# Scan levels as two full-width VectorE operations instead of four half-width ones

**Profile.** One profiled execution on the slowest core, in us unless ns is written; L12 is line 12 of the kernel. 1 busy time (PEld: TensorE's weight loads), 2 busy tenths in 40 slices (PEclk: granted clock), 3 DMA queues, 4 the chain that ended last, 5 costly groups with the idle time before them and its releaser, 6 DMA issues.

```text
span 217.1 us, 4420 instructions; the slowest of 8 cores (212.1 to 217.1 us)
## 1 busy us (share of the span) xinstructions
PE 197.1 (91%) x1524; PEld 180.5 (83%) x1524; DVE 170.8 (79%) x533; ACT 107.6 (50%) x265; POOL 99.8 (46%) x106
## 2 busy tenths in 40 slices
PE   7799997978999999899899999999976769999993
PEld 5678986977798998899799999999964546899992
DVE  2778978789768879976768889978979956299883
ACT  2299747851251336555578646764821000377560
POOL 6418697751110048998773473254241202045430
PEclk9999999999679999999999999999999965999999
DMA  6999213110000005220000000000000000000000
GB/s 131 246 316 333 76 49 100 48 48 3 3 0 3 0 3 145 66 81 3 0 0 5 0 5 0 0 3 0 0 0 5 0 0 0 3 2 0 3 2 24
DMA packets 5240, 9.25 MB, mean 43 GB/s; under 512 B 698, under 2 KB 1850, under 8 KB 5218
## 3 DMA queue, kind: packets, MB, share of 16 engines
q1 hardware_dynamic: 4930, 8.87, 14.0%
q10 hardware_dynamic: 288, 0.10, 0.2%
HBM read 8.84 MB, written 0.13 MB: 41 GB/s over the span
## 4 chain that ended last, share of the span: by engine, by line
PE 57%; DVE 12%; issue 2%; POOL 2%; ACT 1%; DMA 1%; DVEq 0%; ACTq 0%
PE bank L392 53%; PE bank L1229 2%; DVE gw L886 2%; DVE hid L1048 1%; DMA raw<-in_w 1%; DVE x L1241 1%; DVE h_buf L1081 1%; PE bank L508 1%; POOL w_lo L1284 1%; DVE astats L869 1%; DVE gw L863 1%; ACT s_buf L1042 0%; ACT h_hi L1087 0%; DVE x_own L1241 0%; PE bank L679 0%
## 5 line engine op out<-in xcount | busy, mean ns | idle before, releaser
L392 PE MATMUL bank<-xT_hi,w_hi 128*128 128x256 f32 x184 | 55.7, 303 | 2.3 <-DVE hid L1048 1.7
L392 PE MATMUL bank<-xT_lo,w_hi 128*128 128x256 f32 x184 | 51.6, 281 | 0.0
L392 PE MATMUL bank<-xT_hi,w_lo 128*128 128x256 f32 x184 | 51.4, 279 | 0.0
L1172 ACT ACTIVATE hid<-bank,cols 128x256 f32<-128x256 f32 x96 | 38.9, 476 | 18.0 <-PE bank L392 17.6
L1194 POOL TENSOR_TENSOR h_lo<-hid,h_hi 128x512 fp32r<-128x512 f32 x21 | 27.9, 1327 | 40.9 <-DVE h_hi L1184 40.9
L392 PE MATMUL bank<-h_hi,w_hi 128*128 128x256 f32 x140 | 41.3, 295 | 0.9 <-POOL h_lo L1096 0.8
L392 PE MATMUL bank<-h_hi,w_lo 128*128 128x256 f32 x140 | 39.5, 282 | 0.0
L392 PE MATMUL bank<-h_lo,w_hi 128*128 128x256 f32 x140 | 39.5, 282 | 0.0
L392 PEld LDWEIGHTS bank<-xT_hi,w_hi 128*128 128x128 f32 x184 | 34.7, 188 | 5.5 <-DVE hid L1048 4.2
L392 PEld LDWEIGHTS bank<-xT_hi,w_lo 128*128 128x128 f32 x184 | 34.8, 189 | 0.2 <-issue 0.2
L392 PEld LDWEIGHTS bank<-xT_lo,w_hi 128*128 128x128 f32 x184 | 34.6, 188 | 0.1
(11 more groups left out here) (160 smaller groups left out, 346.2 us busy)
## 6 DMA issues: line engine op xcount, KB each, us to landing
raw<-in_w SPq DMA_DIRECT2D x16, 256.0 KB, 2.9
rows<-in_rows SPq DMA_DIRECT2D x1, 772.5 KB, 10.6
gw<-in_w SPq DMA_DIRECT2D x3, 256.0 KB, 6.6
gw<-in_w SPq DMA_DIRECT2D x1, 512.0 KB, 8.7
gw<-in_w SPq DMA_DIRECT2D x1, 448.0 KB, 9.8
gw<-in_w SPq DMA_DIRECT2D x1, 384.0 KB, 7.3
gw<-in_wt SPq DMA_DIRECT2D x1, 320.0 KB, 10.2
x<-in_x SPq DMA_DIRECT2D x2, 128.0 KB, 3.1
```

Source lines behind the costliest of these rows:

```text
L392: return nc.tensor.matmul(dst, lhsT, rhs, start=start, stop=stop)
L1172: nc.scalar.activation(half_of(hid[:, G % 4, :], k), half_of(UP[G % 2], k), ACT.Silu, bias=cols[:, t:t + 1]).then_inc(m_silu, 1)
```

**Timings so far.**

| what | value |
|---|---|
| time, median of 3 | 217.64 us (217.51 to 218.85) |
| profiled execution | 218.88 us, span of the slowest core 217.1 us, of all cores 212.1 to 217.1 us |
| PE busy in the span | 197.1 us (91%) |
| DVE busy | 170.8 us (79%) |
| ACT, POOL busy | 107.6 us (50%), 99.8 us (46%) |
| chain that ended last, by engine | PE 57%, DVE 12%, issue 2%, POOL 2%, ACT 1% |

**Task.**

```
q, k = silu(q), 1 - sigmoid(lg)           # lg, q, v are products of x
g = log_sigmoid(lg)
def step(S, inp):
    qt, kt, vt, gt = inp
    S = exp(gt)[..., None] * S + kt[..., None] * vt[..., None, :]
    return S, einsum('bhd,bhde->bhe', qt, S)
_, o = scan(step, S0, (q, k, v, g))       # 512 positions
x = x + layernorm(o * gate) @ W_out.T
```

**Modification.** Level 0 keeps its two operations (`q side 0`, and `decay q 0` under the name `decay 0`). For each of levels 1 to 6 "k side" and "q side" become one operation `sides` over 256 elements per partition (even blocks from the rows of k and its decay, odd blocks from those of q and its decay), and "decay k" and "decay q" one in-place operation `decays`. The rows lie in another order in their buffer, so that a single access pattern can step between them. The orders of TensorE, ScalarE and VectorE are written anew, for the whole kernel; their lengths in work are the same but for the merged steps. The idle steps of the scan hang on `sides n` where they hung on `k side n`.

```diff
-            rows_ = [gw[:, c, n, :] for n in range(11)]
+            rows_ = [gw[:, c, n, :] for n in (1, 3, 2, 0, 4, 5, 6, 7, 8, 9, 10)]
...
+        def alternating(two_rows, h):
+            partitions, (row, _), _ = two_rows.ap
+            return bass.AP(two_rows.tensor, two_rows.offset, [partitions, [2 * h, W // (2 * h)], [row + h, 2], [1, h]])
+        def last_of_other(row, h):
+            partitions, _ = row.ap
+            return bass.AP(row.tensor, row.offset + 2 * h - 1, [partitions, [2 * h, W // (2 * h)], [-h, 2], [0, h]])
...
-                    nc.vector.tensor_tensor(xe, ke, re, ALU.mult).then_inc(v, 1)
...
-                        dve.wait_ge(v, V[f"decay q {lv - 1}"])
-                        nc.vector.tensor_tensor(xo, qo, fo, ALU.mult).then_inc(v, 1)
-                elif what == "decay k":
-                    nc.vector.tensor_tensor(re, re, last_of(fo, h), ALU.mult).then_inc(v, 1)
...
-                    dve.wait_ge(v, V[f"decay k {lv}" if lv else "q side 0"])
-                    nc.vector.tensor_tensor(fo, fo, last_of(fe, h), ALU.mult).then_inc(v, 1)
+            elif what == "sides":
...
+                    dve.wait_ge(v, V[f"decays {lv - 1}"])
+                    dve.wait_ge(pt, SCAN_T.index(f"level {lv - 2}") + 1)
+                nc.vector.tensor_tensor([gX0, gX1][lv % 2].rearrange("p (s two h) -> p s two h", two=2, h=h),
+                                        alternating(gw[:, c, 0:2, :], h), alternating(gw[:, c, 2:4, :], h),
+                                        ALU.mult).then_inc(v, 1)
+            elif what == "decays":
+                h = LEVELS[lv]
+                both = alternating(gw[:, c, 2:4, :], h)
+                nc.vector.tensor_tensor(both, both, last_of_other(gF, h), ALU.mult).then_inc(v, 1)
...
 TENSOR_ORDER = in_order("""
-    idle.5:0-1 norm.0:0 route.0:0 idle.5:2-5 up0.0:0 idle.5:6 up0.0:1 norm.1:0 up0.0:2 route.0:1 up0.0:3 route.1:0
+    norm.0:0 idle.5:0-2 norm.1:0 route.0:0 up0.0:0-1 route.1:0 idle.5:3-4 up0.0:2 idle.5:5 route.0:1 idle.5:6-8
...
-    scan.0:15 scan.1:2-4 idle.0:1-2 scan.0:16 scan.1:5-6 scan.0:17 scan.1:7-8 idle.0:3-4 scan.1:9-11 norm.4:0
+    idle.0:1 scan.1:4 scan.0:16 scan.1:5-7 idle.0:2 scan.0:17 scan.1:8-9 idle.0:3-4 scan.1:10-11 norm.4:0 idle.0:5
```

More of the change, by code:

```diff
@@ L130 @@
                ("oT", 1)])
-SCAN_STEPS_V = ["q side 0", "decay q 0", *[f"{what} {n}" for n in range(1, LV)
-                                           for what in ("k side", "q side", "decay k", "decay q")],
+SCAN_STEPS_V = ["q side 0", "decay 0", *[f"{what} {n}" for n in range(1, LV) for what in ("sides", "decays")],
                 "decayed k", "decayed q", "state", "gated", "stats", "moments", "add"]
@@ L144 @@
 IDLE_START, IDLE_NEXT, IDLE_STEP, IDLE_EARLY = 20, 3, 5, 12
-IDLE = [[(0, "k side 5"), (0, "decayed q"), (0, "gated"), (0, "add"), (1, "q side 0"), (1, "k side 2"), (1, "k side 4"),
-         (1, "k side 5"), (1, "k side 6")],
+IDLE = [[(0, "sides 5"), (0, "decayed q"), (0, "gated"), (0, "add"), (1, "q side 0"), (1, "sides 2"), (1, "sides 4"),
+         (1, "sides 5"), (1, "sides 6")],
         ["stats", "moments"], ["bias 0", "stats 0", "stats 1", "moments", "scale"],
@@ L177 @@
-    down0.1:3 scan.0:7 down0.1:4-5 scan.0:8-9 end0.1:0 scan.0:10 idle.0:0 scan.0:11-13 norm.3:0 scan.0:14 scan.1:0-1
-    scan.0:15 scan.1:2-4 idle.0:1-2 scan.0:16 scan.1:5-6 scan.0:17 scan.1:7-8 idle.0:3-4 scan.1:9-11 norm.4:0
-    idle.0:5 scan.1:12 up0.2:0 route.2:0 scan.1:13 up0.2:1 scan.1:14 up0.2:2 scan.1:15 up0.2:3 route.2:1 up0.2:4
-    scan.1:16 idle.0:6-8 spread0.2:0 scan.1:17 up0.2:5-6 spread0.2:1 up0.2:7-8 spread0.2:2 norm.5:0 up0.2:9-10
-    spread0.2:3 route.3:0 down0.2:0 up0.3:0-1 down0.2:1 spread0.2:4 up0.3:2-3 spread0.2:5 down0.2:2 route.3:1 up0.3:4
@@ L182 @@
[L182 to L191, removed]
@@ L192 @@
-    up1.2:12 down1.2:7-9 sum1.2:2 up1.2:13 down1.2:10 sum1.2:3 up1.2:14 down1.2:11 sum1.2:4 up1.2:15 down1.2:12
-    sum1.2:5 down1.2:13-15 sum1.2:6-7""")
-SCALAR_ORDER = in_order("""
[L195 to L207, removed]
@@ L208 @@
-VECTOR_ORDER = in_order("""
[L209 to L230, removed]
@@ L231 @@
-GPSIMD_ORDER = in_order("""
-    norm.0:0 turn.0:0 norm.1:0 split0.0:0-1 down0.0:0 split0.0:2 split1.0:0-1 down0.0:1-2 split1.0:2-5 turn.0:1
-    split1.0:6 norm.2:0 split1.0:7 down0.1:0-1 split1.0:8-10 down0.1:2-3 split1.0:11 down0.1:4-5 norm.3:0 scan.0:0
-    norm.4:0 scan.1:0 split1.0:12-17 norm.5:0 down0.2:0 split1.0:18-19 down0.2:1 split1.0:20-21 down0.2:2-3
-    split1.0:22-23 down0.2:4 split1.0:24 down0.2:5 split1.0:25-27 down0.3:0-1 norm.6:0 down0.3:2-5 split1.0:28-29
-    down1.0:0 norm.7:0 down1.0:1-4 split1.0:30-31 down1.0:5-6 down1.1:0-1 norm.8:0 down1.1:2-6 fire.0:0 norm.9:0
-    fire.1:0 look.0:0 norm.10:0 down1.2:0-6""")
+    norm.0:0 idle.5:0-2 norm.1:0 route.0:0 up0.0:0-1 route.1:0 idle.5:3-4 up0.0:2 idle.5:5 route.0:1 idle.5:6-8
@@ new lines @@
+    spread0.0:0 up0.0:3-4 spread0.0:1 idle.5:9 up0.0:5-8 spread0.0:2 idle.5:10 up0.0:9 spread0.0:3 down0.0:0
+    route.1:1 up0.0:10 spread0.0:4 up0.1:0 down0.0:1 spread0.0:5 down0.0:2 up0.1:1-2 spread0.1:0 down0.0:3 idle.5:11
+    turn.0:0 up0.1:3-4 down0.0:4-5 up0.1:5 end0.0:0 up0.1:6-7 spread0.1:1-2 up0.1:8 norm.2:0 up0.1:9 spread0.1:3
+    down0.1:0 scan.0:0-1 up0.1:10 scan.0:2-5 spread0.1:4 down0.1:1-2 spread0.1:5 down0.1:3 scan.0:6-7 down0.1:4-5
+    scan.0:8-9 end0.1:0 scan.0:10-11 idle.0:0 scan.0:12-13 norm.3:0 scan.0:14 scan.1:0-1 scan.0:15 scan.1:2-3
@@ new lines @@
+    idle.0:1 scan.1:4 scan.0:16 scan.1:5-7 idle.0:2 scan.0:17 scan.1:8-9 idle.0:3-4 scan.1:10-11 norm.4:0 idle.0:5
+    scan.1:12-13 route.2:0 up0.2:0 scan.1:14 up0.2:1 scan.1:15 up0.2:2 idle.0:6 scan.1:16 up0.2:3 route.2:1 scan.1:17
+    idle.0:7 up0.2:4-5 idle.0:8 spread0.2:0 up0.2:6-7 spread0.2:1 norm.5:0 up0.2:8-9 down0.2:0 spread0.2:2 up0.2:10
+    route.3:0 up0.3:0 spread0.2:3 up0.3:1 down0.2:1 up0.3:2 spread0.2:4 up0.3:3 down0.2:2 up0.3:4 spread0.2:5
+    route.3:1 up0.3:5-6 spread0.3:0 down0.2:3 spread0.3:1 down0.2:4-5 spread0.3:2 up0.3:7 end0.2:0 spread0.3:3
@@ new lines @@
+    up0.3:8-9 down0.3:0-1 norm.6:0 up0.3:10 spread0.3:4 down0.3:2 route.4:0 spread0.3:5 up1.0:0-1 down0.3:3-5
+    up1.0:2-3 end0.3:0 up1.0:4-5 down1.0:0-1 up1.0:6 norm.7:0 down1.0:2 up1.0:7 sum1.0:0 route.5:0 up1.0:8
+    down1.0:3-5 sum1.0:1 up1.0:9 down1.0:6 up1.0:10 down1.0:7 sum1.0:2 up1.0:11-12 down1.0:8-9 up1.0:13-14 sum1.0:3
+    down1.0:10-11 up1.0:15 sum1.0:4 down1.0:12 up1.1:0 sum1.0:5 up1.1:1 down1.0:13 up1.1:2 down1.0:14-15 up1.1:3
+    sum1.0:6 up1.1:4 down1.1:0 sum1.0:7 down1.1:1-2 up1.1:5 norm.8:0 sum1.1:0 down1.1:3 up1.1:6-7 fire.0:0 down1.1:4
@@ new lines @@
+    fire.0:1 up1.1:8-9 down1.1:5 up1.1:10-11 sum1.1:1 down1.1:6 up1.1:12-13 down1.1:7-9 sum1.1:2 down1.1:10 sum1.1:3
+    up1.1:14-15 down1.1:11 sum1.1:4-5 down1.1:12-13 sum1.1:6 down1.1:14-15 sum1.1:7 norm.9:0 fire.1:0-1 idle.1:0-1
+    idle.2:0-4 look.0:0-4 idle.3:0-4 idle.4:0-1 norm.10:0 idle.4:2 up1.2:0-1 route.6:0 up1.2:2-3 down1.2:0 up1.2:4-5
+    down1.2:1 up1.2:6 down1.2:2-3 up1.2:7 sum1.2:0 down1.2:4 up1.2:8-9 down1.2:5 up1.2:10 sum1.2:1 down1.2:6-7
+    sum1.2:2 up1.2:11-12 down1.2:8-9 sum1.2:3 up1.2:13 down1.2:10 up1.2:14 sum1.2:4 up1.2:15 down1.2:11-13 sum1.2:5
@@ new lines @@
+    down1.2:14-15 sum1.2:6-7""")
+SCALAR_ORDER = in_order("""
+    norm.0:0 split0.0:0 norm.1:0 split0.0:1 up0.0:0-1 route.0:0 split0.0:2 onehot.0:0 route.0:1 route.1:0 up0.0:2
+    split0.0:3-4 up0.0:3-4 turn.0:0 down0.0:0 up0.0:5 turn.0:1 down0.0:1 up0.0:6 split0.0:5 up0.0:7-8 split1.0:0
+    down0.0:2 split1.0:1 up0.0:9 down0.0:3 up0.0:10 up0.1:0 route.1:1 down0.0:4 split1.0:2 down0.0:5 up0.1:1
+    split1.0:3-4 up0.1:2-3 turn.0:2 down0.1:0 up0.1:4 end0.0:0 up0.1:5-7 split1.0:5 down0.1:1 norm.2:0 up0.1:8-9
+    down0.1:2 scan.0:0-2 up0.1:10 scan.0:3 down0.1:3-5 scan.0:4 end0.1:0 scan.0:5 norm.3:0 split1.0:6 scan.1:0-3
+    scan.0:6 scan.1:4 norm.4:0 split1.0:7 scan.1:5 split1.0:8-10 up0.2:0 route.2:0 up0.2:1 split1.0:11 scan.1:6
+    up0.2:2-3 route.2:1 up0.2:4 split1.0:12 up0.2:5 split1.0:13 up0.2:6 down0.2:0 up0.2:7-8 norm.5:0 down0.2:1
+    up0.2:9-10 up0.3:0 down0.2:2 up0.3:1 route.3:0 down0.2:3 up0.3:2-3 split1.0:14 down0.2:4 up0.3:4 route.3:1
+    split1.0:15 down0.2:5 up0.3:5-6 down0.3:0-1 end0.2:0 up0.3:7-9 down0.3:2-3 norm.6:0 up0.3:10 down0.3:4-5
+    up1.0:0-1 route.4:0 end0.3:0 up1.0:2-4 sum1.0:0 up1.0:5 norm.7:0 up1.0:6-8 route.5:0 sum1.0:1 up1.0:9 sum1.0:2
+    up1.0:10 sum1.0:3 up1.0:11-14 sum1.0:4-5 up1.0:15 up1.1:0-2 sum1.0:6-7 up1.1:3-4 sum1.1:0 up1.1:5 norm.8:0
+    sum1.1:1 up1.1:6-9 sum1.1:2 up1.1:10-12 sum1.1:3 up1.1:13 sum1.1:4 up1.1:14-15 sum1.1:5-7 norm.9:0 look.0:0
+    norm.10:0 up1.2:0-5 sum1.2:0 route.6:0 up1.2:6-7 sum1.2:1 up1.2:8-9 sum1.2:2 up1.2:10 sum1.2:3 up1.2:11-12
+    sum1.2:4 up1.2:13-15 sum1.2:5-7""")
@@ new lines @@
+VECTOR_ORDER = in_order("""
+    wgate.0:0 norm.0:0-1 norm.1:0-1 norm.0:2-3 wgate.0:1 norm.1:2 split0.0:0 route.0:0-3 norm.1:3 route.0:4 up0.0:0
```

(76 more changed lines are left out.)

**Outcome.** The kernel after takes 211.37 us (median of 4 runs, 211.16 to 212.57); the kernel before, run beside it, took 218.25 us. Times are medians of all runs, while the ratios with their intervals are of the runs in the faster of the kernel's two states, so a ratio is not quite the quotient of the two times.

A forecast was written before the change was run, and what follows sets the result against it. VectorE's queue was taken to bound the scan; shorter levels would save 1.2 to 1.7 us on an undisturbed core, with clock dips of 2 to 3 us each going or coming. Forecast 216.0 us, range 212.8 to 219.0.

The forecast's parts named there:

- the orders were put at nothing: Whole kernel: no gain was counted for the new orders; they were only said to move the fill and the clock dips.
- the fill: TensorE's products of zeros in its waits: put elsewhere by new orders, they might add clock dips, ending near 219.8 us.
- VectorE's queue sets how fast the scan runs: Scan: VectorE, busy 4.84 of 5 us against TensorE's 4.20, sets the pace; shortening its queue reaches the end at least partly.
- The saving of a level: Two scans' 12 levels: 0.77 us each instead of 0.91, 1.7 us of VectorE in all, 1.2 to 1.7 us at the end.
- The clock: Slowest core: the change moves TensorE's pauses, so clock dips may go or come, each worth 2 to 3 us.

**Why the prediction was wrong.**

The forecast was 216.0 us, 212.8 to 219.0 us; the kernel took 211.37 us against 218.25 us before. The direction was right, the size and the main reason were not.

**Main cause.** The new orders of the four engines bring most of the gain, the merge the smaller part. With the new orders and the old four operations a level the kernel took 214.27 us where the kernel before took 219.12 us (ratio 0.9743, 0.9662 to 0.9824); with the merge and the old orders it took 219.61 us (ratio 1.0009, 0.9964 to 1.0053). The span averaged over the eight cores, which hangs less on one core's clock than the time does, was 215.1 us before, 210.3 us with the new orders alone, 214.4 us with the merge alone and 208.6 us with both. That is some 5 us for the orders, and 0.7 us for the merge in the old orders and up to 1.7 us on top of the new ones. The last figure is rough: the kernel with both ran apart from the others, and the kernel before moved between 215.0 and 215.5 us from one experiment to another.

**The step that failed: the orders were put at nothing.** The forecast let the new orders move only the fill and the clock, and its sum holds no term for them. Alone, with four operations a level, they shortened the part from the first norm to the norm before the second scan from 52.7 to 50.2 us on the fastest core (53.2 to 51.0 us on the median core), and the part from the third FFN call's norm to the last norm from 111.7 to 110.1 us (113.9 to 111.3 us). The rows for it lay in the trace of the kernel before: from the first FFN call's x update to the second's TensorE stood idle 3.4 of 20.8 us on a core at full clock (1.5 of 16.9 us with the new orders alone), and for 1.3 us of that it waited for VectorE, which a GpSimd operation had held for 1.1 us in a 0.28 us step.

**A second step that failed: "VectorE's queue sets how fast the scan runs".** That was read from one window, 50 to 55 us, where VectorE was busy 4.84 of 5 us. From the first scan's x update to the second's TensorE was busy 14.85 of 15.00 us, 3.8 us of it with products of zeros, and with the merge alone the stretch took 15.03 us, though VectorE had 0.7 us less to do. In the first scan TensorE did wait 1.3 us for VectorE, but for a step that GpSimd held and not for the number of steps. The busy share of a window does not tell which engine ends last in the next.

**The orders act as a whole.** New orders only up to the norm before the second scan gave 217.60 us against 219.54 us. New orders only after it gave 218.92 us against 219.54 us, with a clock that fell in the scan on all eight cores, so that run does not show what the late orders are worth at a full clock. With the change made in full but the splits of the second FFN's weights put back, it was 216.24 us against 219.54 us: TensorE again waited 2.9 us in the third and fourth FFN calls in place of 0.2 us. The same splits moved early in the old orders made the kernel slower, 226.05 us against 218.84 us. GpSimd then worked in the middle of VectorE's levels and held it (0.8 us for a 0.28 us step), waited 4.5 us itself, and the clock fell twice on every core; what each of these cost isn't shown.

**The saving of a level.** The term was about right: 0.77 us was forecast for a level of VectorE alone, and 0.79 us was measured where the next level waits for nothing but VectorE (0.91 us before). But in 24 of 32 places in the kernel after, where the next level follows at once, it waited for TensorE. Compared within the same orders and at a full clock, the part from the norm before the first scan to the norm before the third FFN call went from 30.4 to 29.5 us by the merge in the old orders, and from 29.5 to 28.3 us in the new ones; to the norm before the second FFN's second call, the kernel with the new orders then took 43.1 us with the merge and without it. That is close to the 1.2 to 1.7 us of the forecast, but partly by luck. In the old orders most of it came of a collision between VectorE and GpSimd that the merge moved away (53.2 to 52.2 us up to the norm before the second scan), which the forecast did not know of. In the new orders no run separates what the shorter levels did from what else moved.

**The clock.** The forecast was right that its falls cost time and may go or come. They are not the main cause: with the new orders alone the mean granted clock was no higher than before (0.974 and 0.976) and the mean span 4.8 us shorter, and on the cores with a mean clock of at least 0.996 (five before, five after) the median span was 212.8 us before and 208.8 us after, 4 of the 6.9 us that the time gained. The falls did cost the slowest core less after: the cores lay 5.0 us apart in the profiled execution before (1.3 to 6.1 us in other executions) and 1.5 to 2.7 us in the four runs after. The falls after lie mostly at 160 to 176 us, where core 5's TensorE waits for VectorE anyway: six cores took 66.9 to 67.1 us from the norm before the second FFN's second call to the last norm, one of them without a fall, one with 3.4 us of low clock and four with 6.8 us in all; the other two, with 6.8 us in one piece, took 67.7 us. In the scan a fall of 6.8 us cost 2.1 us before (14.84 us for 12.77 us), and one of 3.4 us cost 0.7 us after (13.32 us for 12.61 us). What makes the clock fall on all eight cores with the old orders up to the scan and the new ones behind it stays open; no run here changed TensorE's idle time alone.

**What to carry to other kernels.**

When a change comes with new orders, price the orders first: count the idle time of the engine that ends last, stretch by stretch, and see what released it. Compare two schedules only at points where that engine has done the same steps, or work moved across the cut passes for a gain. In this kernel a long GpSimd operation did best beside VectorE steps that read PSUM, not beside steps with two SBUF inputs: with one such collision gone, a core was 1.0 us faster up to the second scan. Lists that belong together should move together: the splits on ScalarE and GpSimd moved alone cost 7.2 us, more than the 6.9 us that the whole change brought.
